# The last tile of a two-layer transformer kernel: its MLP in halves of the compared columns, and its output products spread over its last heads

## The chip, the cores and the metric

The kernel runs on one core of one Trainium2 chip. The metric is the device time of one execution in microseconds. Before the change the median of three executions is 759.44 us (758.34 to 761.36).

## What is computed

Two layers work on one sequence of 1024 rows of 256 values. Layer 0 is a Mamba-2 mixer and a mixture of experts; the change does not touch it. Layer 1 is attention with 16 heads of 128 over 4 key heads, a gate on its output, and then an MLP whose hidden values are pruned two out of four. The part that matters here is this:

```python
qkv = x @ w_qkv.T                      # attention: q, gate, k, v
...
out = out * jax.nn.sigmoid(gate)
return out @ w_o.T                     # "wo"
...
h = jax.nn.silu(x @ w_gate) * (x @ w_up)          # "gu", 1024 columns
g = h.reshape(B, S, I // 4, 4)
_, idx = jax.lax.top_k(jnp.abs(g), 2)             # keep the 2 largest of each 4 neighbours
h_sparse = (g * mask).reshape(B, S, I)            # "sparse"
return h_sparse @ w_down                          # "down"
...
x = x + ga * attention(layernorm(x));  x = x + gb * mlp(layernorm(x))
```

## The kernel before

The sequence is cut into 8 tiles of 128 rows, tile 0 to tile 7 (`LAST` in the change), and layer 1 walks through 128 heads, n = 16 * tile + head. No scheduler is at work: `layer1_steps` makes a list of steps, one per head, and each of the five engines goes through the same list in its own program order. At step n an engine does its part of the heads (scores four heads ahead, exponential three ahead, the low half of the probabilities two ahead, values of head n itself), and then the pieces that the hand-written table `BESIDE` names for this head. A piece is a tuple such as `("gu", -1, 2)`: gate or up product number 2, of the tile one before that of the head. "A" and "B" are both VectorE (DVE), in this order within the step.

`values(n)` on PE needs the probabilities of head n turned by a DMA transpose, which SyncE issues from a wait on DVE's low half. `gated(i, g)` on DVE multiplies the gate into the four heads of group g and frees the PSUM slot O0 of that group. `("wo", i, g)` on PE is the output product of group g, 4 matmuls of 128x256 in f32; the four groups add up in one PSUM bank. Then, for tile i: `att` adds it to x (DVE), `stats`, `rstd` (GpSimd, POOL), `norm`, `h4T` is turned on PE, modulated on ScalarE (ACT) and split in two f16 halves on POOL (`h4_split`); `gu` 0 to 3 are four banks of 512 columns on PE (even: gate, odd: up), with a tanh on ACT and two multiplications on DVE; `abs` on ACT; `sparse` 0, 1 and 2 on DVE: three comparisons, four sums of them, four masking products; `hsT` 0 and 1 turn the pruned values on PE and copy them on ACT; `down` is 8 matmuls of 128x256 in f32 on PE and two operations on DVE; `store` writes the tile out.

The w_gate and w_up columns are laid out so that the four neighbours of a group of four lie 256 columns apart (j = 0 to 3, g = 0 to 255), which lets DVE compare whole blocks. Bank c // 2 of `gu` holds two of the four j for all 256 g.

After head 127 the heads are over but tiles 6 and 7 are not. In the kernel before the list simply runs on for 32 more steps, of which only the `BESIDE` pieces are left, in the order of that table: all of tile 7's `wo` first, then `hsT` of tile 6, `h4T` of tile 7, `down` of tile 6, `gu` of tile 7 and so on.

Every PSUM bank has a slot name (M0 to M2, S0, S1, O0, X0, X1); `layer1_jobs` gives each PE piece its slot, in turn. `claim` waits until the last user of the slot is drained, `landed` and `taken` wait for a job's fill and drain.

Of the kernel before, what the change touches and what calls it, by code (L numbers as in the profile page):

```python
# [222 lines left out]
def layer1_jobs(steps):  # L223
    jobs = []
    turns = 0
    for n, works in steps:
        if n is not None and live(n + S_AHEAD):
            jobs.append((("S", *head(n + S_AHEAD)), f"S{(n + S_AHEAD) % 2}"))
        for at, work in enumerate(works.get("PE", ())):
            slots = ALL_SLOTS if n is None and at < 12 else WIDE_SLOTS if n in WIDE else MAIN_SLOTS  # L230
            if work[0] == "wo" and work[2]:
                continue
            jobs.append((work[:2] if work[0] == "wo" else work, slots[turns % len(slots)]))
            turns += 1
# [4 lines left out]


def build(nc, consts_d, tables_d, vectors_d, x_d, W_in_d, W_out_d, Wg_d, W1_d, W3_d, W2_d, sw1_d,
# [4 lines left out]
    with ctx:  # L246
# [398 lines left out]
        def _(pe):  # L645
# [294 lines left out]
            def beside_pe(work):  # L940
# [33 lines left out]
                elif kind == "gu":  # L974
# [5 lines left out]
                    ps = claim(work).rearrange("p (j g) -> p j g", j=2)  # L980
                    for k in range(KD):
                        for a, b in PAIRS:
                            last = mm(ps, h4T[:, a, k, :], w_gu[:, c % 2, b, k, c // 2 * 2:c // 2 * 2 + 2, :],
                                      k == 0 and (a, b) == PAIRS[0], k == KD - 1 and (a, b) == PAIRS[-1])
# [28 lines left out]
        def _(eng):  # L1013
# [183 lines left out]
            def beside_act(work):  # L1197
# [67 lines left out]
                elif kind == "ffn":  # L1265
                    part, (hi, _) = ffn_part(i)
                    eng.wait_ge(ffn_full[i % 2], 16 * (i // 2 + 1))
                    ac(hi, part, ACT.Copy, scale=W_SCALE).then_inc(ffn_hi, 1)
                elif kind == "abs":
                    taken(eng, ("gu", i, 3))  # L1270
                    ac(tb[:, :], sg[:, :], ACT.Abs).then_inc(gu_abs, 1)
                elif kind == "hsT":
                    g = rest[0]
                    if i:
                        landed(eng, ("down", i - 1))
                    landed(eng, work)
                    ac(hsT[:, 4 * g:4 * g + 4, :], ps.rearrange("p (h t) -> p h t", h=4), ACT.Copy).then_inc(is_drained(work), 1)
# [12 lines left out]
        def _(eng):  # L1290
# [352 lines left out]
            def beside_dve(work):  # L1643
# [76 lines left out]
                elif kind == "sparse":  # L1720


                    size = tb[:, :].rearrange("p (j g) -> p j g", j=4)
                    next1, next2, next3 = cmp_w[:, 2:5, :], cmp_w[:, 5:7, :], cmp_w[:, 7, :]
                    if rest[0] == 0:
                        eng.wait_ge(gu_abs, i + 1)
                        if i:
# [4 lines left out]
                    elif rest[0] == 1:  # L1732
                        own()
                        mark(tt(cmp_w[:, 0:2, :], next1[:, 0:2, :], next2, ALU.add))
# [2 lines left out]
                        ends, middle = cmp_w[:, 0:7:6, :], cmp_w[:, 1:6:4, :]
                        mark(tt(ends, ends, next3.unsqueeze(1).to_broadcast([P, 2, D]), ALU.add))
# [252 lines left out]
```

## Time and profile before

| | |
|---|---|
| median of 3 executions | 759.44 us |
| lowest, highest | 758.34, 761.36 us |
| the profiled execution: own time | 759.59 us |
| its span in the trace | 757.8 us |
| mean granted TensorE clock | 0.95 |

The trace shows one execution. Its own time is 1.79 us more than its span, which runs from the first instruction to the last. The last DVE operation ends at 754.99 us; what follows is the write of the last tile and the end of the program. PE's instruction ends are modelled by the profiler, and each f32 matmul shows as two records. In the timeline a row can stand for several neighbouring instructions (x96); its duration is that of the whole row.

### The profile page before, as it was taken

The numbers are of one execution on the slowest core, as the hardware profiler recorded it, in microseconds if no ns is written. First come the engines' busy times: TensorE is split into PE (matmuls) and PEld (weight loads), VectorE is DVE, ScalarE is ACT, GpSimd is POOL, SyncE is SP. The second block draws the span as 40 slices with busy tenths as digits, with TensorE's granted clock in tenths as the row PEclk, the third lists the DMA queues.
The fourth block names the chain that finished last, engine by engine and source line by source line (L and its number), as shares of the span: only waits on it lengthen the run. The fifth ranks groups of instructions, "written<-read, shape, count | busy, mean of one in ns | idle before, by whom it ended". The sixth has DMA issues, their size and how long they took to land.

```text
span 757.8 us, 14813 instructions
## 1 busy us (share of the span) xinstructions
PE 666.0 (88%) x5082; PEld 475.9 (63%) x5082; DVE 565.1 (75%) x1210; ACT 448.0 (59%) x1213; POOL 308.6 (41%) x395
## 2 busy tenths in 40 slices
PE   5999998998777768789989899999999999999884
PEld 4546666687335546457667567667767776777653
DVE  4687776747356885888888779888888997987633
ACT  2765552343237666775766675866868677678321
POOL 2005775600576445546455437336533732310000
PEclk9989999699988989999999999999999999999997
DMA  9202800834224544444444544665656565775600
GB/s 319 81 0 84 305 1 27 262 128 145 64 51 103 132 116 103 97 84 75 98 102 85 105 91 98 125 100 96 135 111 126 121 136 120 136 146 129 111 7 8
DMA packets 220459, 82.67 MB, mean 109 GB/s; under 512 B 197377, under 2 KB 214629, under 8 KB 220384
## 3 DMA queue, kind: packets, MB, share of 16 engines
q1 hardware_dynamic: 218464, 78.62, 44.9%
q0 software_dynamic: 768, 2.06, 0.9%
q10 hardware_dynamic: 1152, 1.05, 0.4%
q8 instruction: 41, 0.67, 0.4%
q14 instruction: 34, 0.28, 0.1%
HBM read 29.30 MB, written 4.19 MB: 44 GB/s over the span
## 4 chain that ended last, share of the span: by engine, by line
PE 43%; DVE 17%; issue 11%; POOL 9%; ACT 9%; DMA 8%; SPq 3%; ACTq 0%; DVEq 0%; POOLq 0%
PE psum L657 41%; DMA arena<-arena 5%; DVE arena L1624 2%; ACT arena L1183 2%; DVE arena L1633 2%; DVE arena L1682 1%; SPq L623 1%; DMA arena<-dtb 1%; ACT arena L1194 1%; POOL arena L1919 1%; DVE arena L1692 1%; DVE arena L1641 1%; DMA x<-in_x 1%; ACT arena L1244 1%; POOL arena L1793 1%
## 5 line engine op out<-in xcount | busy, mean ns | idle before, releaser
L657 PE MATMUL psum<-arena 128*128 128x128 f16 (+6 forms) x4598 | 617.5, 293 | 64.1 <-ACT arena L1183 19.2
L657 PEld LDWEIGHTS psum<-arena 128*128 128x128 f16 (+2 forms) x4598 | 420.4, 122 | 231.0 <-issue 72.8
L1194 ACT ACTIVATE arena<-arena 128x128 f16<-128x128 f32 (+7 forms) x128 | 99.5, 777 | 109.6 <-DVE arena L1629 85.3
L1633 DVE SCALAR_TENSOR_TENSOR arena<-arena 128x128 f16<-128x128 f32 (+7 forms) x128 | 114.2, 893 | 38.0 <-ACT arena L1194 36.9
L1624 DVE TENSOR_REDUCE arena<-psum 128x1 f32<-128x128 f32 (+7 forms) x128 | 94.8, 741 | 17.6 <-PE psum L657 17.5
L1183 ACT ACTIVATE arena<-psum,arena 128x128 f32<-128x128 f32 (+7 forms) x128 | 94.2, 736 | 12.8 <-DVE arena L1624 12.6
L1791 POOL TENSOR_SCALAR ln_t<-ln_mv 128x1 f32<-128x1 f32 (+1 forms) x28 | 7.6, 272 | 96.4 <-DVE ln_mv L1315 95.2
L1244 ACT ACTIVATE arena<-psum 128x128 f32<-128x128 f32 x160 | 41.6, 275 | 6.9 <-PE psum L657 6.8
L1924 POOL TENSOR_TENSOR dtb<-arena,route 128x512 f16<-128x512 f32 x21 | 24.9, 1187 | 47.4 <-ACT route L1252 47.4
L1919 POOL TENSOR_TENSOR arena<-arena 128x512 f32<-128x512 f32 x24 | 38.6, 1608 | 10.2 <-DVE arena L1682 9.7
L1793 POOL TENSOR_TENSOR arena<-arena,half_neg 128x4 f32<-128x4 f32 x40 | 41.0, 1026 | 3.3
L1924 POOL TENSOR_TENSOR dtb<-g_row,route 128x512 f16<-128x512 f32 x16 | 18.8, 1176 | 46.2 <-ACT route L1252 46.2
L1692 DVE SCALAR_TENSOR_TENSOR arena<-arena 128x128 f32<-128x128 f32 x96 | 29.8, 370 | 7.8 <-issue 5.3
L1791 POOL TENSOR_SCALAR arena<-arena 128x4 f32<-128x4 f32 x40 | 8.2, 205 | 61.4 <-ACT arena L1244 61.3
L1244 ACT ACTIVATION_READ_ACCUMULATOR arena<-psum 128x1 f32 x160 | 33.1, 207 | 0.0
L1147 ACT ACTIVATE arena<-arena 128x512 f16<-128x512 f32 x20 | 11.7, 623 | 32.3 <-DVE arena L1570 22.5
L657 PE MATMUL psum<-mask_h,ident_h 128*128 128x128 bf16 x128 | 28.7, 224 | 0.0
L1188 ACT ACTIVATE arena<-arena 128x1 f32<-128x1 f32 x128 | 26.0, 203 | 4.2
L1870 POOL DMA_INDIRECT arena<-expert_outputs,slot_u x8 | 8.3, 1039 | 47.9 <-DVE arena L1590 46.2
L1359 DVE SCALAR_TENSOR_TENSOR arena<-arena,vectors 128x512 f32<-128x512 f32 x30 | 22.5, 768 | 7.2 <-ACT arena L1046 6.5
L1682 DVE TENSOR_TENSOR arena<-psum,arena 128x512 f32<-128x512 f32 x40 | 27.2, 679 | 0.0
L1919 POOL TENSOR_TENSOR g_row<-g_row,arena 128x512 f32<-128x512 f32 x16 | 23.6, 1474 | 6.9 <-DVE arena L1682 6.7
(194 smaller groups left out, 815.3 us busy)
## 6 DMA issues: line engine op xcount, KB each, us to landing
arena<-in_W SPq DMA_DIRECT2D x16, 352.0 KB, 6.8
arena<-in_wqkv SPq DMA_DIRECT2D x20, 256.0 KB, 2.9
arena<-arena SPq DMA_TRANSPOSE x134, 3.2
arena<-in_W SPq DMA_DIRECT2D x8, 256.0 KB, 4.8
arena<-in_wo SPq DMA_DIRECT2D x8, 256.0 KB, 3.0
arena<-in_wmod SPq DMA_DIRECT2D x3, 512.0 KB, 5.7
arena<-in_W_in SPq DMA_DIRECT2D x1, 1156.0 KB, 9.7
x<-in_x SPq DMA_DIRECT2D x2, 512.0 KB, 5.8
```

The source lines that it names most:

```text
L657: return nc.tensor.matmul(out, lhsT=lhsT, rhs=rhs, start=start, stop=stop)
L1183: ac(pr[:, n % 2, 0:keys(n)], bank(("S", i, h))[:, 0:keys(n)], ACT.Exp, bias=nmax[:, n % 4:n % 4 + 1], accum_out=rsum[:, n % 4:n % 4 + 1]) ...
L1188: ac(rsum_sc[:, n % 4:n % 4 + 1], rsum[:, n % 4:n % 4 + 1], ACT.Copy, scale=1.0 / P_SCALE).then_inc(rsum_scaled, 1)
L1194: ac(ph[:, n % 2, 0:keys(n)], pr[:, n % 2, 0:keys(n)], ACT.Copy, scale=rinv[:, n % 4:n % 4 + 1]).then_inc(p_hi, 1)
L1244: last = ac(rope_of(r_no, 1)[:, a, :], ps[:, a * P:(a + 1) * P], ACT.Square, accum_out=q_ss[:, r_no % 2, a:a + 1])
L1624: nc.vector.reduce_max(nmax[:, n % 4:n % 4 + 1], bank(("S", i, h))[:, 0:keys(n)], AX_X, negate=True).then_inc(maxed, 1)
L1633: stt(ph[:, n % 2, keys(n):2 * keys(n)], pr[:, n % 2, 0:keys(n)], rinv[:, n % 4:n % 4 + 1], ph[:, n % 2, 0:keys(n)], ALU.mult, ALU.subtrac ...
L1682: tt(t2.rearrange("p h (r d) -> p h r d", r=2), by_head(ps).rearrange("p h (r d) -> p h r d", r=2)[:, :, ::-1, :], table(rope_S[:, qk, :]) ...
L1692: last = stt(t[:, a, :], t[:, a, :], q_rs[:, b, a:a + 1], rope_E[:, qk, :], ALU.mult, ALU.add)
L1793: return tt(out, tmp, half_neg[:, 0:n], ALU.pow)
L1919: tt(t1, t1, t2, ALU.add).then_inc(rope_sum, 1)
L1924: tt(lo, rope_of(r_no, 0), hi, ALU.subtract).then_inc(qk_lo, 1)
```

## The change

Steps of heads 0 to 124 are as before. Output products of tile 7's groups 0, 1 and 2 go in steps 13, 14 and 15 of its own heads, each just ahead of `values` of that step, and their sum holds slot M2 from then on. The 32 steps after head 127 are replaced by one step, `TAIL`, with an order of its own for each engine. In it `gu` of tile 7 works on all four j of half the g: banks 0 and 1 are gate and up of g 0 to 127, banks 2 and 3 those of g 128 to 255. So `abs`, `sparse`, `hsT` and `down` of tile 7 each come in two halves. The halves' comparison results and turned values lie in the buffer of the turned probabilities (`cmp_last`, `hsT_last`), and S0 and S1 serve as further slots.

```diff
+BEFORE_LAST, LAST = NT - 2, NT - 1
+LAST_WO = {13: 0, 14: 1, 15: 2}
+TAIL = {
+    "PE": [("wo", LAST, 3), ("h4T", LAST), ("hsT", BEFORE_LAST, 0), ("hsT", BEFORE_LAST, 1), ("gu", LAST, 0), ("gu", LAST, 1),
+           ("gu", LAST, 2), ("gu", LAST, 3), ("down", BEFORE_LAST), ("hsT", LAST, 0), ("down", LAST, 0), ("hsT", LAST, 1),
+           ("down", LAST, 1)],
+    "ACT": [("h4T", LAST), ("hsT", BEFORE_LAST, 0), ("hsT", BEFORE_LAST, 1), ("gu", LAST, 0), ("abs", LAST, 0), ("gu", LAST, 2),
+            ("abs", LAST, 1), ("hsT", LAST, 0), ("hsT", LAST, 1)],
+    "A": [("sparse", BEFORE_LAST, 1), ("att", LAST), ("stats", "ln4", LAST), ("norm", "ln4", LAST), ("sparse", BEFORE_LAST, 2),
+          ("gu", LAST, 0), ("gu", LAST, 1), ("gu", LAST, 2), ("sparse", LAST, 0, 0), ("gu", LAST, 3), ("sparse", LAST, 1, 0),
+          ("sparse", LAST, 2, 0), ("down", BEFORE_LAST), ("sparse", LAST, 0, 1), ("sparse", LAST, 1, 1), ("sparse", LAST, 2, 1),
+          ("down", LAST)],
+    "POOL": [("rstd", "ln4", LAST), ("h4T", LAST)],
+    "SP": [("store", BEFORE_LAST), ("store", LAST)],
+}
...
-    for n in range(-S_AHEAD, NHEADS + 2 * HQ):
+    for n in range(-S_AHEAD, NHEADS):
...
+        if t == LAST and h in LAST_WO:
+            works["PE"] = works.get("PE", []) + [("wo", LAST, LAST_WO[h])]
...
+    steps.append((NHEADS, TAIL))
...
+            if n is not None and n >= NHEADS + min(LAST_WO) - HQ:
+                slots = ("M2",) if work[0] == "wo" else ("M0", "M1") if n < NHEADS else ("M0", "M1", "S0", "S1")
...
+        cmp_last = PT_words[:, 0:T].bitcast(BF16).rearrange("p (v c g) -> p v c g", v=2, c=8)
+        hsT_last = PT_words[:, T:2 * T].rearrange("p (k t) -> p k t", k=FF // P)
...
+                            if i == LAST:
+                                part = w_gu[:, c % 2, b, k, :, c // 2 * P:(c // 2 + 1) * P]
...
+                elif kind == "down" and i == LAST:
+                    half = rest[0]
+                    taken(pe, ("hsT", i, half))
+                    ps = bank(work[:2]) if half else claim(work[:2])
+                    for j in range(4):
+                        last = mm(ps[:, 0:D], hsT_last[:, 4 * half + j, :], wdown[:, 2 * j + half, :], half + j == 0,
+                                  half == 1 and j == 3)
...
+                elif kind == "abs" and i == LAST:
+                    cols = slice(rest[0] * 512, rest[0] * 512 + 512)
+                    taken(eng, ("gu", i, 2 * rest[0] + 1))
+                    ac(tb[:, cols], sg[:, cols], ACT.Abs).then_inc(gu_abs, 1)
...
-                    size = tb[:, :].rearrange("p (j g) -> p j g", j=4)
-                    next1, next2, next3 = cmp_w[:, 2:5, :], cmp_w[:, 5:7, :], cmp_w[:, 7, :]
+                    half = rest[1] if i == LAST else 0
+                    compared = cmp_last[:, half] if i == LAST else cmp_w
+                    width = P if i == LAST else D
+                    at = half * 512
+                    size = tb[:, at:at + 4 * width].rearrange("p (j g) -> p j g", j=4)
+                    next1, next2, next3 = compared[:, 2:5, :], compared[:, 5:7, :], compared[:, 7, :]
```

PE around the end of the heads, before. The rows of 128x128 are `values` of heads 124 to 127 and the last gate product; those of 128x256 are `wo` of tile 7 (L657 is the helper that issues every matmul):

```order
L657 MATMUL psum<-arena 128x512 x6
L657 MATMUL psum<-arena 128x128 x120
L657 MATMUL psum<-arena 128x256 x16
L992 MATMUL psum<-consts,arena 128x128 x8
L956 MATMUL psum<-consts,arena 128x128 x2
```

The same place in the changed kernel (the helper is L682 there), up to `wo`'s group 3:

```order
L682 MATMUL psum<-arena 128x512 x6
L682 MATMUL psum<-arena 128x128 x48
L682 MATMUL psum<-arena 128x256 x4
L682 MATMUL psum<-arena 128x128 x24
L682 MATMUL psum<-arena 128x256 x4
L682 MATMUL psum<-arena 128x128 x24
L682 MATMUL psum<-arena 128x256 x4
L682 MATMUL psum<-arena 128x128 x24
L682 MATMUL psum<-arena 128x256 x4
```

Three of the four groups of `wo` have moved ahead of `values` of heads 125, 126 and 127, one each.

PE behind that, before, from `hsT` of tile 6 (L992) and `h4T` (L956) on: `down` of tile 6, `gu`, `hsT` and `down` of tile 7:

```order
L992 MATMUL psum<-consts,arena 128x128 x8
L956 MATMUL psum<-consts,arena 128x128 x2
L657 MATMUL psum<-arena 128x256 x8
L657 MATMUL psum<-arena 128x512 x24
L992 MATMUL psum<-consts,arena 128x128 x8
L657 MATMUL psum<-arena 128x256 x8
```

And in the changed kernel, from `h4T` (L981) and `hsT` of tile 6 (L1019) on:

```order
L981 MATMUL psum<-consts,arena 128x128 x2
L1019 MATMUL psum<-consts,arena 128x128 x8
L682 MATMUL psum<-arena 128x512 x24
L682 MATMUL psum<-arena 128x256 x8
L1019 MATMUL psum<-consts,arena 128x128 x4
L682 MATMUL psum<-arena 128x256 x4
L1019 MATMUL psum<-consts,arena 128x128 x4
L682 MATMUL psum<-arena 128x256 x4
```

`h4T` has passed `hsT` of tile 6, `down` of tile 6 has gone behind all of `gu`, and tile 7's `hsT` and `down` alternate by halves.

DVE at the end, before: the last `gu` product of tile 7 (L1719), `sparse` 0 (L1729 to L1731), 1 (L1734 to L1739) and 2 (L1744), and `down`:

```order
L1719 TENSOR_TENSOR arena<-arena,psum 128x512 [waits drained_M0,filled_M1]
L1729 TENSOR_TENSOR arena<-arena 128x768 [waits filled_M0,gu_abs]
L1730 TENSOR_TENSOR arena<-arena 128x512
L1731 TENSOR_TENSOR arena<-arena 128x256
L1734 TENSOR_TENSOR arena<-arena 128x512 [waits dve]
L1735 TENSOR_TENSOR arena<-arena 128x512
L1738 TENSOR_TENSOR arena<-arena 128x2x256 [waits dve]
L1739 TENSOR_TENSOR arena<-arena 128x2x256
L1744 SCALAR_TENSOR_TENSOR arena<-arena 128x256 [waits dve]
L1744 SCALAR_TENSOR_TENSOR arena<-arena 128x256 x3
L1751 SCALAR_TENSOR_TENSOR xtmp<-psum,g_row 128x256 [waits x_out,x_att,filled_M1]
L1753 TENSOR_TENSOR x<-x,xtmp 128x256 [waits drained_M1]
```

In the changed kernel, from `gu` 2 of tile 7 (L1758) to `down` of tile 6 (L1797):

```order
L1758 SCALAR_TENSOR_TENSOR arena<-arena,psum 128x512 [waits filled_S1,gu_tanh,filled_S0]
L1775 TENSOR_TENSOR arena<-arena 128x384 [waits gu_abs]
L1776 TENSOR_TENSOR arena<-arena 128x256
L1777 TENSOR_TENSOR arena<-arena 128x128
L1761 TENSOR_TENSOR arena<-arena,psum 128x512 [waits drained_S0,filled_S1]
L1780 TENSOR_TENSOR arena<-arena 128x256 [waits dve]
L1781 TENSOR_TENSOR arena<-arena 128x256
L1784 TENSOR_TENSOR arena<-arena 128x2x128 [waits dve]
L1785 TENSOR_TENSOR arena<-arena 128x2x128
L1790 SCALAR_TENSOR_TENSOR arena<-arena 128x128 [waits dve]
L1790 SCALAR_TENSOR_TENSOR arena<-arena 128x128 x3
L1797 SCALAR_TENSOR_TENSOR xtmp<-psum,g_row 128x256 [waits x_out,x_att,filled_M0]
```

Each of the eleven pruning operations has half the columns. The first half of them now surrounds the last `gu` product, `down` of tile 6 follows, and the second half of `sparse` and `down` of tile 7 stand behind it.

## Rows read from the trace of the kernel before

**Rows 1.** The page: PE's busy time; granted clock of TensorE in 40 slices.

```profile
PE 666.0 (88%) x5082; PEld 475.9 (63%) x5082; DVE 565.1 (75%) x1210; ACT 448.0 (59%) x1213; POOL 308.6 (41%) x395
...
PEclk9989999699988989999999999999999999999997
```

**Rows 2.** Chain that ended last, from 715 us: start us, us, what.

```profile
728.22 9.05 PE psum L657 x34
...
748.42 5.66 PE psum L657 x16
```

**Rows 3.** Timeline, last heads: start us, us, engine, line, operation, [idle before <-releaser].

```profile
708.63 5.53 PE L657 MATMUL psum<-arena 128*128 128x128 f16 x96 [1.07 <-DVE arena L1641]
...
716.20 8.50 PE L657 MATMUL psum<-arena 128*128 128x128 f16 x56 [2.03 <-DMA arena<-arena]
717.82 0.69 DVE L1641 SCALAR_TENSOR_TENSOR arena<-arena,psum 128x512 f32<-128x512 f32 x1 [2.77 <-PE psum L657]
718.43 0.42 DVE L1734 TENSOR_TENSOR arena<-arena 128x512 bf16<-128x512 bf16 x1
...
720.01 1.43 DVE L1744 SCALAR_TENSOR_TENSOR arena<-arena 128x256 f32<-128x256 bf16 x4
...
724.54 1.03 PE L992 MATMUL psum<-consts,arena 128*128 128x128 f32 x8
724.74 0.42 DVE L1705 TENSOR_TENSOR xtmp<-psum,g_row 128x256 f32<-128x256 f32 x1 [3.29 <-PE psum L657]
...
727.78 0.44 PE L956 MATMUL psum<-consts,arena 128*128 128x128 f32 x2 [2.21 <-DVE arena L1321]
...
729.93 0.67 POOL L1927 TENSOR_TENSOR arena<-consts,arena 128x256 f16<-128x256 f32 x1 [2.71 <-ACT consts L1226]
```

**Rows 4.** Instructions by shape on PE, 717.7 to 724.6 us.

```profile
L657 PE MATMUL psum<-arena 128*128 128x256 f32 x32 | 7.2, 380 | 0.0
```

**Rows 5.** Instructions by shape on PE, 733.4 to 738.8 us.

```profile
L657 PE MATMUL psum<-arena 128*128 128x512 f16 x24 | 5.3, 378 | 0.0
```

**Rows 6.** Timeline of the tail, 733 us to the end.

```profile
733.41 0.42 DVE L1751 SCALAR_TENSOR_TENSOR xtmp<-psum,g_row 128x256 f32<-128x256 f32 x1 [5.68 <-PE psum L657]
...
734.76 0.60 ACT L1264 ACTIVATE arena<-psum 128x512 f32<-128x512 f32 x1 [4.91 <-PE psum L657]
735.45 0.69 DVE L1716 SCALAR_TENSOR_TENSOR arena<-arena,psum 128x512 f32<-128x512 f32 x1 [1.16 <-ACT arena L1264]
736.25 0.69 DVE L1719 TENSOR_TENSOR arena<-arena,psum 128x512 f32<-128x512 f32 x1
...
740.64 0.96 DVE L1729 TENSOR_TENSOR arena<-arena 128x768 bf16<-128x768 f32 x1 [1.12 <-ACT arena L1271]
741.52 0.69 DVE L1730 TENSOR_TENSOR arena<-arena 128x512 bf16<-128x512 f32 x1
742.12 0.42 DVE L1731 TENSOR_TENSOR arena<-arena 128x256 bf16<-128x256 f32 x1
742.57 0.42 DVE L1734 TENSOR_TENSOR arena<-arena 128x512 bf16<-128x512 bf16 x1
...
744.16 1.43 DVE L1744 SCALAR_TENSOR_TENSOR arena<-arena 128x256 f32<-128x256 bf16 x4
...
745.65 1.97 PE L992 MATMUL psum<-consts,arena 128*128 128x128 f32 x8 [7.10 <-DVE arena L1744]
...
754.10 0.42 DVE L1751 SCALAR_TENSOR_TENSOR xtmp<-psum,g_row 128x256 f32<-128x256 f32 x1 [8.51 <-PE psum L657]
```

**Rows 7.** Stretches of 0.5 us: busy us of PE, PEld, DVE, ACT, POOL, then PEclk.

```profile
728.00:728.50 0.50, 0.50 (x4) 0.44 (x3) 0.00 (x0) 0.16 (x1) 0.00 (x0) 0.97 0.00 0
728.50:729.00 0.50, 0.50 (x3) 0.40 (x2) 0.00 (x0) 0.50 (x2) 0.00 (x0) 0.50 0.00 0
...
731.50:732.00 0.50, 0.50 (x3) 0.42 (x2) 0.00 (x0) 0.00 (x0) 0.00 (x0) 0.62 0.00 0
...
742.00:742.50 0.50, 0.00 (x0) 0.00 (x0) 0.50 (x2) 0.00 (x0) 0.00 (x0) 0.62 0.00 0
```

More of the change, by code:

```diff
@@ L230, in layer1_jobs @@
             slots = ALL_SLOTS if n is None and at < 12 else WIDE_SLOTS if n in WIDE else MAIN_SLOTS
-            if work[0] == "wo" and work[2]:
+            if work[0] in ("wo", "down") and len(work) > 2 and work[2]:
                 continue
-            jobs.append((work[:2] if work[0] == "wo" else work, slots[turns % len(slots)]))
+            if n is not None and n >= NHEADS + min(LAST_WO) - HQ:
+                slots = ("M2",) if work[0] == "wo" else ("M0", "M1") if n < NHEADS else ("M0", "M1", "S0", "S1")
+            jobs.append((work[:2] if work[0] in ("wo", "down") else work, slots[turns % len(slots)]))
             turns += 1
@@ L979, in beside_pe @@
                     pe.wait_ge(h4_split, i + 1)
-                    ps = claim(work).rearrange("p (j g) -> p j g", j=2)
+                    ps = claim(work).rearrange("p (j g) -> p j g", j=4 if i == LAST else 2)
                     for k in range(KD):
                         for a, b in PAIRS:
-                            last = mm(ps, h4T[:, a, k, :], w_gu[:, c % 2, b, k, c // 2 * 2:c // 2 * 2 + 2, :],
-                                      k == 0 and (a, b) == PAIRS[0], k == KD - 1 and (a, b) == PAIRS[-1])
+                            part = w_gu[:, c % 2, b, k, c // 2 * 2:c // 2 * 2 + 2, :]
+                            if i == LAST:
+                                part = w_gu[:, c % 2, b, k, :, c // 2 * P:(c // 2 + 1) * P]
+                            last = mm(ps, h4T[:, a, k, :], part, k == 0 and (a, b) == PAIRS[0], k == KD - 1 and (a, b) == PAIRS[-1])
                     last.then_inc(is_filled(work), 1)
@@ L993, in beside_pe @@
                     last.then_inc(is_filled(work), 1)
+                elif kind == "down" and i == LAST:
[5 more added lines that the diff above has]
+                                  half == 1 and j == 3)
+                    if half:
+                        last.then_inc(is_filled(work[:2]), 1)
                 elif kind == "down":
@@ L1273, in beside_act @@
                     g = rest[0]
-                    if i:
+                    if i == LAST:
+                        eng.wait_ge(pv_done, NHEADS)
+                    elif i:
                         landed(eng, ("down", i - 1))
                     landed(eng, work)
-                    ac(hsT[:, 4 * g:4 * g + 4, :], ps.rearrange("p (h t) -> p h t", h=4), ACT.Copy).then_inc(is_drained(work), 1)
+                    ac(hsT_of(i)[:, 4 * g:4 * g + 4, :], ps.rearrange("p (h t) -> p h t", h=4), ACT.Copy).then_inc(is_drained(work), 1)
             for n, works in steps:
@@ L1733, in beside_dve @@
                         own()
[L1734 removed]
+                        mark(tt(compared[:, 0:2, :], next1[:, 0:2, :], next2, ALU.add))
                         mark(tt(next2, next1[:, 1:3, :], next2, ALU.add))
                         own()
[L1737 to L1738 removed]
+                        ends, middle = compared[:, 0:7:6, :], compared[:, 1:6:4, :]
+                        mark(tt(ends, ends, next3.unsqueeze(1).to_broadcast([P, 2, width]), ALU.add))
                         mark(tt(middle, middle, next1[:, 0:3:2, :], ALU.subtract))
@@ L1741, in beside_dve @@
                         own()
-                        for j, (op, at) in enumerate(((ALU.is_ge, 1.5), (ALU.is_ge, 0.5), (ALU.is_lt, 0.5), (ALU.is_lt, 1.5))):
-                            cols = sg[:, j * D:(j + 1) * D]
-                            last = stt(cols, cmp_w[:, (0, 1, 5, 6)[j], :], at, cols, op, ALU.mult)
+                        for j, (op, bound) in enumerate(((ALU.is_ge, 1.5), (ALU.is_ge, 0.5), (ALU.is_lt, 0.5), (ALU.is_lt, 1.5))):
+                            cols = sg[:, at + j * width:at + (j + 1) * width]
+                            last = stt(cols, compared[:, (0, 1, 5, 6)[j], :], bound, cols, op, ALU.mult)
                         last.then_inc(sparse_ready, 1)
```

7 lines of the change are left out of this document (4 added, 3 removed).

## Prediction

> **What bounds the kernel now.** I read the page first: PE is busy for 666.0 us of the 757.8, and only in the last of the 40 slices is its granted clock well down, at 7 tenths [rows 1]. So the change, which touches nothing before head 125, can only act on the last 50 us, and there I read the chain that ended last and the timeline. The reader should see that after head 127 nothing overlaps any more: the chain goes from engine to engine, one tile at a time.
>
> In order: PE runs 96 matmuls (`values` of 124, the last gate product, `values` of 125 and 126) from 708.63 to 714.16, then idles 2.03 us for the DMA transpose of head 127 [rows 3]. At 716.20 begin 24 matmuls for head 127 (at 5.53/96 each: 1.38 us, to 717.58) and `wo`, to 724.70 [rows 3]. DVE adds it from 724.74, `h4T` is on PE at 727.78, and POOL delivers the split at 730.60 [rows 3]. By then PE has begun `down` of tile 6, and the chain has it and `gu` as one piece from 728.22 [rows 2]; DVE gets `down` at 733.41 and ACT the first `gu` bank at 734.76 [rows 6], so `gu` starts near 733.37 and is held up by `down`, not by its operands. DVE prunes from 740.64 to 745.59; `hsT`, its copies and `down` follow, DVE starts the last two operations at 754.10 and ends at 754.99 [rows 6]. `down` of tile 7 takes 5.66 us for 8 matmuls [rows 2].
>
> The clock matters here. It is full through the short gaps at the end of the heads, falls at the turn to 728.5 after PE had stood 2.21 us before `h4T` [rows 3, 7], is back near 731.9, falls again at 742.1 in the long idle stretch before `hsT` [rows 6, 7], and is still low for most of the last `down`. Price of a step at either level: `wo`'s 32 records (16 matmuls) took 7.2 us at full clock, 0.445 us per matmul or 1.78 us per four [rows 4]; the last `down` shows 2.83 us per four, mostly low [rows 2]. Eight transposes take 1.03 us high and 1.97 us low [rows 3, 6]. A `gu` bank is 5.3/4 = 1.33 us high [rows 5] and twice that low.
>
> **The change, part by part.** All times are against the profiled execution, 759.59 us, which lies 0.15 us above the median of the runs shown; the step from the last DVE operation to its end stays as it is, since the last store is the same.
>
> *1. Output products among the heads.* `wo` groups 0 to 2 cost 3 x 1.78 = 5.34 us, and only 2.03 us of it falls in the wait for the transpose. That transpose waits for `values` of head 124 and DVE's low half, both ahead of everything moved, so it lands where it did. `values` of 127 starts at 708.63 + 5.53 + 5.34 = 719.50 and ends at 720.88. Now a wait becomes visible which three groups of `wo` used to cover: the last group needs slot O0 freed by DVE's `gated`, 0.24 us to its start and 0.69 us for it [rows 3]. The last group runs from 721.85 to 723.63, against 724.70: **gain 1.07 us**. Nothing queues behind the moved groups except `values`, whose only reader is `gated`. DVE fits `sparse` 1 of tile 6 (1.58 us [rows 3]) between `gated` and `att`, ending at about 723.3, just in time.
>
> *2. `h4T` and `gu` ahead of `down` of tile 6.* Same chain to `h4T`: 3.08 us after `wo`, so 726.71, and the split 2.82 us later [rows 3], 729.53. DVE does `sparse` 2 of tile 6 only after the norm (1.43 us, to about 728.1), then PE has 8 transposes, 1.03 to 1.97 us, to between 729.2 and 730.1. I take 729.9 for the start of `gu`, since PE stands more than before (3.1 us, then 1.0 us) and the clock will fall. **Gain 3.5 us** on 733.37. The copies of `hsT` go between on ACT, free then.
>
> *3. `gu` with a low clock at first.* Before, `gu` came after the clock had risen. Now its first bank, perhaps two, falls where the clock is low. With the clock back where it was (731.9) the first bank is done near 732.2 instead of 734.72: **1.0 us of the gain is given back**. `down` of tile 6 is behind `gu`: 732.2 + 3 x 1.33 + 3.56 = 739.8.
>
> *4. DVE from there.* Tanh at 732.25, DVE 0.69 later, second product 0.80 after that [rows 6], done 734.43. ACT does half an `abs`, then the tanh of bank 2 (0.60 each [rows 6], to 735.7), and DVE's product of it ends at 736.4. From here DVE has no wait. Price of half a pruning: the whole is 4.95 us. A 256-column f32 operation takes 0.42 and one of 768 takes 0.96 [rows 6], so 1.05 ns a column; 384, 256 and 128 columns fewer save 0.80 in all. A bf16 sum of 512 costs as much as 256 in f32, so four of them save 0.13 each, and four masking products 0.13 each: 1.88 in all. Half a pruning is 3.07 us, two are 6.14, **1.2 more than before**, all of it the fixed part of eleven more instructions. No narrower operation of these kinds is in the rows. The bound below is this price; the bound above has every half operation but the first stay at the 0.35 us start to start that 0.42 operations show, about 4.2 us a half. I take the lower: from 768 to 256 columns the time is linear. So: first half with the last `gu` product (0.60) inside ends at 736.35 + 3.07 + 0.60 = 740.0, `down` of tile 6 takes 0.89 (to 740.9; PE delivered it at 739.8), the second half ends at 744.0, against 745.59: 1.6 us ahead.
>
> *5. The last half.* While DVE prunes the second half, PE and ACT finish `hsT` 0 and `down` half 0. What is left after 744.0 was 9.4 us before (745.59 to 754.99). High clock: 0.56 for four transposes with their release, 0.65 copy, 1.83 for four matmuls, 0.91 on DVE: 3.95, end at 747.9. Low clock: half 0 (740.0 + 1.0 + 0.7 + 2.83 = 744.5) holds PE 0.5 us longer, then 1.0, 0.65, 2.85, 0.91: end at 749.9. Gain in all: **7.1 us (high) or 5.1 us (low)**.
>
> Which? PE's pauses before the last `down` are now 0.4 to 2 us instead of 7.1, which speaks for high, but its work between them is thin, and ahead of the fall at 728.5 stood a pause of 2.21 us [rows 3, 7]. I take the middle, a little toward low: 5.9 us, 759.59 - 5.9 = **753.7 us**. The two prices stand for themselves; the Trainium skill, "TensorE: Matmul & The Clock Gate", Part 1, says that half rate is the default and that only sustained activity releases it; the rows agree in that the clock was low for most of a `down` that came after idleness, and by that rule alone the sum would be the low one, 754.5.
>
> Against halving speaks the skill's "VectorE: DVE Perf Modes", the section on the TRN2 errata: each operation on SBUF pays a fixed latency, so many small tiles pay it many times, and at least 512 columns are advised. By its 151 cycles per f32 operation, an estimate, eleven more cost 1.7 us instead of 1.2; back-to-back starts of 0.35 for 0.42 us operations show here that part of it overlaps.
>
> **Rivals.**
> *A. The clock stays up through the tail.* Then `gu` starts at 729.55, its first bank is done 1.3 us earlier, and the end is the high one: gain 8.4, **751.2 us**. For it: PE's longest pause is 3.1 us, where it was 7.1. Against: the fall at 728.5 had a pause of 2.21 us before it.
> *B. The halves cost DVE more than linear.* The bound above adds 2 x 1.15: gain 3.6, **756.0 us**; the same if the moved `wo` gains nothing and the clock is low throughout the end.
> *C. The clock stays low to the end, and `down` of tile 6 becomes the wait.* In DVE's queue it stands ahead of the second half of the pruning. `gu` from 730.1 at the low clock takes 10.6 us, `down` 5.66: it lands at 746.4 instead of 739.8, and DVE waits. Then 0.89 + 3.07 + 5.4 us: 755.8, 0.8 later than now, **760.4 us**, slower. It decides once `down` lands past 740.0, us for us, and turns to a loss beyond 745.6. Against it: in [rows 7] the clock came back at 731.9, while PE was busy with `down`.
> *D. The reordering does not shorten the path*, because the end was set by something I don't see (a store, a code load): **759.4 us**. Against it, the chain has no piece of that kind.
>
> **How the numbers follow.** Forecast (gain 4.9 to 7.3, 752.3 to 754.7): 0.60. A 0.12, B 0.17, C 0.04, D 0.07. The range reaches up to B and down to A: 751.3 to 756.2, with the high end for B and the low one for most of A; it leaves out C, D and the rims. Within 0.5% is what a measurement of this kernel can tell from no change, 3.8 us, so 755.6 is the threshold: the forecast and A are faster, and B for two thirds; C and D are the same, C partly slower. Faster 0.84, same 0.13, slower 0.03.
>
> **What would show it.** PE's idle before `values` of 127 is gone, and a gap of about 1 us stands before `wo`'s last group. `att` starts near 723.7 and `gu` near 729.9, its first bank at half clock. `down` of tile 6 follows `gu` without a pause. DVE runs from about 735.7 to 744.0 without a wait over 0.3 us. The last pause of DVE before `down` of tile 7 is 3.1 to 5 us instead of 8.51. I am wrong if DVE waits for `down` of tile 6, if half a pruning takes over 3.6 us, or if `values` of 127 waits beyond 719.5.

## The result, and the profile after

| | before | changed |
|---|---|---|
| first comparison: median of 4 executions | 759.09 us | 752.13 us (748.71 to 754.39) |
| ratio, 95% interval | | 0.9891 (0.9852 to 0.9929) |
| second comparison (12 executions of the changed kernel) | 760.86 us | 754.86 us (749.59 to 757.12) |
| ratio, 95% interval | | 0.9927 (0.9903 to 0.9951) |
| third comparison (6 executions) | 761.78 us | 753.48 us (748.75 to 756.38) |
| ratio, 95% interval | | 0.9878 (0.9841 to 0.9914) |
| the profiled execution: own time, span | 759.59, 757.8 us | 754.39, 752.6 us |

The kernel is faster. Each ratio is against executions of the kernel before that were made beside it, and is not the quotient of the two medians. Weighted by the inverse squares of their intervals' widths the three ratios give 0.991, some 7 us; I forecast 5.9 us (753.7 us), and the first ratio times the 759.44 us of the forecast is 751.2 us, just below the range, which began at 751.3.

```profile
span 752.6 us, 14824 instructions
...
PEclk9989999699998989999999989999999999999999
```

The last slice of the granted clock, 7 before [rows 1], is now 9. The comparison of the two profiled executions needs care: `gated` of group 2, an operation ahead of everything that the change moves, starts at 707.90 us before and at 710.18 us after. So I measure a *tail*: from that operation's start to the end of the last DVE operation. It was 754.99 - 707.90 = 47.09 us and is 750.47 - 710.18 = 40.29 us: **6.80 us less**. Two further profiles of the changed kernel give 40.18 and 39.87 us; of the kernel before there is this one profile alone.

The timeline of the changed kernel around the end of the heads, in the columns of [rows 3]:

```profile
710.18 0.68 DVE L1683 SCALAR_TENSOR_TENSOR arena<-arena,psum 128x512 f32<-128x512 f32 x1
...
710.92 12.24 PE L682 MATMUL psum<-arena 128*128 128x128 f16 x144 [1.07 <-DVE arena L1683]
...
723.27 0.69 DVE L1683 SCALAR_TENSOR_TENSOR arena<-arena,psum 128x512 f32<-128x512 f32 x1 [5.93 <-PE psum L682]
...
724.01 2.00 PE L682 MATMUL psum<-arena 128*128 128x256 f32 x8 [0.86 <-DVE arena L1683]
...
726.05 0.42 DVE L1747 TENSOR_TENSOR xtmp<-psum,g_row 128x256 f32<-128x256 f32 x1 [0.62 <-PE psum L682]
...
728.96 1.43 DVE L1790 SCALAR_TENSOR_TENSOR arena<-arena 128x256 f32<-128x256 bf16 x4
...
729.10 0.44 PE L981 MATMUL psum<-consts,arena 128*128 128x128 f32 x2 [3.09 <-DVE arena L1363]
...
731.24 0.68 POOL L1973 TENSOR_TENSOR arena<-consts,arena 128x256 f16<-128x256 f32 x1 [2.71 <-ACT consts L1262]
...
731.97 10.05 PE L682 MATMUL psum<-arena 128*128 128x512 f16 x40
```

PE no longer waits for the transpose of head 127: 144 records without a pause, to 723.16. `gated` of group 3 is 723.27, the last group of `wo` (8 records) follows at 724.01 after 0.86 us in which nothing covers it. In offsets from `gated` of group 2: addition of `wo` at 15.87 (before 16.84 [rows 3]), `h4T` at 18.92 (before 19.88), `gu` at 21.79 where it was near 25.5. The last part of tile 6's pruning (728.96) has moved behind the norm. The granted clock there, in the columns of [rows 7]:

```profile
730.50:731.00 0.50, 0.50 (x5) 0.50 (x6) 0.00 (x0) 0.50 (x2) 0.00 (x0) 1.00 0.00 0
731.00:731.50 0.50, 0.50 (x5) 0.50 (x3) 0.00 (x0) 0.47 (x2) 0.26 (x1) 0.52 0.00 0
...
734.00:734.50 0.50, 0.50 (x3) 0.17 (x2) 0.00 (x0) 0.00 (x0) 0.00 (x0) 0.57 0.00 0
```

It falls at 731.0 and is back at 734.4, so nearly all of the first `gu` bank is at 1.2 GHz: from 731.97 to the tanh at 734.74. Then, in the columns of [rows 6]:

```profile
734.74 0.60 ACT L1300 ACTIVATE arena<-psum 128x512 f32<-128x512 f32 x1 [2.14 <-PE psum L682]
...
738.75 0.55 DVE L1775 TENSOR_TENSOR arena<-arena 128x384 bf16<-128x384 f32 x1
...
740.35 0.28 DVE L1780 TENSOR_TENSOR arena<-arena 128x256 bf16<-128x256 bf16 x1
...
741.40 0.90 DVE L1790 SCALAR_TENSOR_TENSOR arena<-arena 128x128 f32<-128x128 bf16 x4
742.22 0.42 DVE L1797 SCALAR_TENSOR_TENSOR xtmp<-psum,g_row 128x256 f32<-128x256 f32 x1
...
743.01 0.55 DVE L1775 TENSOR_TENSOR arena<-arena 128x384 bf16<-128x384 f32 x1
...
745.19 0.90 DVE L1790 SCALAR_TENSOR_TENSOR arena<-arena 128x128 f32<-128x128 bf16 x4
...
746.15 0.66 PE L1019 MATMUL psum<-consts,arena 128*128 128x128 f32 x4 [0.39 <-DVE arena L1790]
...
747.55 2.00 PE L682 MATMUL psum<-arena 128*128 128x256 f32 x8 [0.75 <-ACT arena L1319]
749.58 0.43 DVE L1797 SCALAR_TENSOR_TENSOR xtmp<-psum,g_row 128x256 f32<-128x256 f32 x1 [3.49 <-PE psum L682]
```

```profile
746.00:752.00 6.00, 2.65 (x12) 1.85 (x12) 0.94 (x3) 0.60 (x1) 0.00 (x0) 1.00 0.06 22
```

The reader should compare three things with [rows 6]. The halves of the pruning take 2.95 us (738.75 to 742.30, less the 0.60 us of the `gu` product inside) and 3.08 us (743.01 to 746.09). DVE never waits between 738.14 and 746.09. And the last transposes, 4 in 0.66 us, and the last four matmuls, 8 records in 2.00 us, are at 2.4 GHz (granted clock 1.00 from 746 us on), where before eight transposes took 1.97 us and eight matmuls 5.66 us [rows 2, 6].

### The profile page after: what moved, and what is told of

Same layout as the page of the kernel before. It is cut to its first block, busy times and chain, and to the rows that moved or that the text cites. A ratio compares the mean times of both kernels' runs of the same rounds, so it can differ in the third digit from the quotient of the medians.

```text
span 752.6 us, 14824 instructions
## 1 busy us (share of the span) xinstructions
PE 662.1 (88%) x5082; PEld 472.5 (63%) x5082; DVE 566.4 (75%) x1221; ACT 448.4 (60%) x1214; POOL 308.6 (41%) x395
## 4 chain that ended last, share of the span: by engine, by line
PE 43%; DVE 17%; issue 11%; DMA 10%; ACT 9%; POOL 7%; SPq 3%; ACTq 0%; DVEq 0%; POOLq 0%
PE psum L682 41%; DMA arena<-arena 6%; DVE arena L1666 2%; ACT arena L1219 2%; DVE arena L1724 2%; DVE arena L1675 1%; SPq L648 1%; DMA arena<-dtb 1%; POOL arena L1965 1%; ACT arena L1230 1%; DVE arena L1734 1%; DVE arena L1683 1%; DMA x<-in_x 1%; SPq L637 1%; ACT arena L1280 1%
## 5 line engine op out<-in xcount | busy, mean ns | idle before, releaser
L682 PE MATMUL psum<-arena 128*128 128x128 f16 (+6 forms) x4598 | 613.4, 292 | 67.4 <-ACT arena L1219 20.6
L682 PEld LDWEIGHTS psum<-arena 128*128 128x128 f16 (+2 forms) x4598 | 417.8, 122 | 233.1 <-issue 72.9
L1970 POOL TENSOR_TENSOR dtb<-g_row,route 128x512 f16<-128x512 f32 x16 | 18.8, 1178 | 48.4 <-ACT route L1288 48.4
L1734 DVE SCALAR_TENSOR_TENSOR arena<-arena 128x128 f32<-128x128 f32 x96 | 29.8, 371 | 8.2 <-issue 5.7
L682 PE MATMUL psum<-mask_h,ident_h 128*128 128x128 bf16 x128 | 28.7, 224 | 0.0
```

Of the source, the lines that this page charges most:

```text
L682: return nc.tensor.matmul(out, lhsT=lhsT, rhs=rhs, start=start, stop=stop)
L1734: last = stt(t[:, a, :], t[:, a, :], q_rs[:, b, a:a + 1], rope_E[:, qk, :], ALU.mult, ALU.add)
L1970: tt(lo, rope_of(r_no, 0), hi, ALU.subtract).then_inc(qk_lo, 1)
```

## The experiments

Each tail below is from one profiled execution; the change's own three agree within 0.42 us. Experiments 2, 3 and 5 were measured beside the second comparison, with the same 760.86 us before; experiments 4, 6, 7 and 8 beside a fourth set of executions of the kernel before, with a median of 762.25 us.

**1. The changed kernel again.** No edit.

> The changed kernel as it is, for more executions. I read each profile by the length of its tail: from the start of DVE's gated multiplication of group 2 of the last tile (the row of 0.68 us just ahead of the reciprocal of head 127) to the end of the last DVE operation. Before it is 47.09 us, in the changed kernel 40.29. Theory: the change acts in the tail alone, and what scatters by several us from execution to execution lies ahead of it, in heads whose program is the same. Then the tail is 40.3 again within 0.3, while the time of that point itself moves by up to 3 us, and the ratio comes near 1 - 6.8/759 = 0.991. Rival: the change also shortens something ahead of the last heads; then the ratio stays near 0.989 or under it with a narrower interval, and the point ahead of the tail comes earlier than 707.9 us in the profile.

Measured: 754.86 against 760.86 us, ratio 0.9927 (0.9903 to 0.9951), tail 40.18 us, `gated` at 708.91 us. The third comparison: 0.9878, tail 39.87 us, `gated` at 709.10. Over the twelve profiled executions of this study that point, whose program is the same in all, lies between 706.13 and 712.00 us; in that of before it is 707.90, one of the two earliest. So the tail repeats within half a us, while the heads ahead of it scatter by almost as much as the change brings. The half us has one place: the tanh of the first `gu` bank comes 24.56, 24.44 and 24.14 us after `gated`, and from it to the end, which I call the *rest*, the three profiles show 15.73, 15.74 and 15.73 us. Before, that tanh comes at 26.86 and the rest is 20.23 us, so the 6.8 us are 2.3 ahead of it and 4.5 behind it. Whether the change also moves something ahead of the tail isn't settled: the mean of the three tails (40.11) gives 7.0 us, which lies inside all three intervals (5.4 to 11.2, 3.7 to 7.4 and 6.5 to 12.1 us).

**2. The output products alone.**

```diff
 TAIL = {
-    "PE": [("wo", LAST, 3), ("h4T", LAST), ("hsT", BEFORE_LAST, 0), ("hsT", BEFORE_LAST, 1), ("gu", LAST, 0), ...
+    "PE": [("wo", LAST, 3), ("hsT", BEFORE_LAST, 0), ("hsT", BEFORE_LAST, 1), ("h4T", LAST), ("down", BEFORE_LAST),
+           ("gu", LAST, 0), ("gu", LAST, 1), ("gu", LAST, 2), ("gu", LAST, 3), ("hsT", LAST, 0), ("hsT", LAST, 1), ("down", LAST)],
```

The other engines likewise, all of tile 7 whole.

> Only the first part of the change: output products of groups 0 to 2 among the last heads; all that follows in the order of before and in whole tiles. Theory of my sum: wo ends 1.0 us earlier, but DVE has both remaining parts of tile 6's pruning (3.0 us after gated) ahead of its addition, which are no longer covered, so the norm starts no earlier than before: tail 47.0 us, gain 0.1. Rival, that the gain of 1.0 us belongs to the moved products by themselves: tail 46.1.

Measured: ratio 0.9995 (0.9971 to 1.0019), tail 46.20 us. The timeline of this kernel (L1744 adds `wo`, L1787 is the last part of tile 6's pruning):

```profile
709.61 0.68 DVE L1680 SCALAR_TENSOR_TENSOR arena<-arena,psum 128x512 f32<-128x512 f32 x1
...
724.90 1.43 DVE L1787 SCALAR_TENSOR_TENSOR arena<-arena 128x256 f32<-128x256 bf16 x4
726.24 0.42 DVE L1744 TENSOR_TENSOR xtmp<-psum,g_row 128x256 f32<-128x256 f32 x1
...
734.58 0.60 ACT L1297 ACTIVATE arena<-psum 128x512 f32<-128x512 f32 x1 [3.24 <-PE psum L681]
...
748.24 6.66 PE L681 MATMUL psum<-arena 128*128 128x256 f32 x16 [0.79 <-issue]
```

The addition comes 16.63 us after `gated`, 0.2 earlier than before, since the pruning at 724.90 stands ahead of it: the mechanism that I expected, and no gain of 1.0. The tail is nevertheless 0.9 us shorter, as long as the rival said (46.1), but not for the rival's reason: here the clock stayed up through `down` of tile 6 (tanh at 24.97 instead of 26.86), and nearly all of the last `down` was at the low clock (6.66 us instead of 5.66, rest 21.23 us). So two kernels whose tails differ only in the place of `wo` stand 1.7 us apart in one piece and 1.0 us the other way in another by the moments at which the clock fell and rose. The 47.09 us of the kernel before, known from one profile, may be off by as much as that; the whole times don't hang on it.

**3. The new order without the halves.**

```diff
-    "A": [... ("gu", LAST, 2), ("sparse", LAST, 0, 0), ("gu", LAST, 3), ("sparse", LAST, 1, 0),
-          ("sparse", LAST, 2, 0), ("down", BEFORE_LAST), ("sparse", LAST, 0, 1), ("sparse", LAST, 1, 1), ("sparse", LAST, 2, 1),
+    "A": [... ("gu", LAST, 2), ("gu", LAST, 3), ("sparse", LAST, 0), ("sparse", LAST, 1), ("sparse", LAST, 2),
+          ("down", BEFORE_LAST), ("down", LAST)],
...
-        cmp_last = PT_words[:, 0:T].bitcast(BF16).rearrange("p (v c g) -> p v c g", v=2, c=8)
+        cmp_last = PT_words[:, 0:T].bitcast(BF16).rearrange("p (c g) -> p c g", c=8)
...
-                            if i == LAST:
-                                part = w_gu[:, c % 2, b, k, :, c // 2 * P:(c // 2 + 1) * P]
```

> The changed kernel without its halves: products moved and the new order of the tail, but the last tile's gate and up products, absolute values, pruning, turning and down products whole, with its own buffers; down of tile 6 on DVE stands behind the pruning. Theory (halves are worth what they take from behind the pruning, less 1.2 us of extra instructions): tail 41.8 us if TensorE's clock stays high, 44.8 if it falls in the pause of 3.6 us before the last transposes; so the halves bring 1.5 or, with the clock, 4.5 us. Rival: halves bring nothing by themselves and order does all of it: 40.3 us.

Measured: ratio 0.9997 (0.9971 to 1.0022), tail 45.34 us: the case with the low clock. Order and moved products together bring 1.8 us of tail, which the whole time doesn't tell from nothing. Its last transposes and matmuls, and the granted clock in PE's pause ahead of them:

```profile
733.17 0.60 ACT L1296 ACTIVATE arena<-psum 128x512 f32<-128x512 f32 x1 [1.25 <-PE psum L680]
...
744.07 1.97 PE L1015 MATMUL psum<-consts,arena 128*128 128x128 f32 x8 [3.64 <-DVE arena L1786]
...
746.83 6.59 PE L680 MATMUL psum<-arena 128*128 128x256 f32 x16 [0.79 <-issue]
```

```profile
742.00:742.50 0.50, 0.00 (x0) 0.00 (x0) 0.50 (x2) 0.00 (x0) 0.00 (x0) 0.97 0.00 0
742.50:743.00 0.50, 0.00 (x0) 0.00 (x0) 0.47 (x3) 0.00 (x0) 0.00 (x0) 0.50 0.00 0
```

Eight transposes in 1.97 us, eight matmuls in 6.59, after a pause of 3.64 us in which the clock fell.

**4. The same, with the pause filled.**

```diff
-           ("gu", LAST, 2), ("gu", LAST, 3), ("down", BEFORE_LAST), ("hsT", LAST, 0), ("hsT", LAST, 1), ("down", LAST)],
+           ("gu", LAST, 2), ("gu", LAST, 3), ("down", BEFORE_LAST), ("fill", LAST, 15), ("hsT", LAST, 0), ("hsT", LAST, 1),
+           ("fill", LAST, 2), ("down", LAST)],
...
+                elif kind == "fill":
+                    taken(pe, ("S", LAST, HQ - 1))
+                    for _ in range(rest[0]):
+                        mm(psum[:, BANK_OF["X1"], :].rearrange("p (j g) -> p j g", j=4), w_gu[:, 0, 0, 0, 0, 0:P],
+                           w_gu[:, 0, 0, 0, :, 0:P])
```

> The kernel with the new order but whole tiles (order_whole, tail 45.34 us), with 15 matmuls on constants into an unused bank between down of tile 6 and the last transposes, where PE stands for 3.64 us, and 2 more ahead of the last down; nobody reads them. Theory: of the 5.05 us that lie between order_whole and the changed kernel, most is TensorE's clock, which falls in that pause and doubles eight transposes and eight matmuls. With the clock held up the tail is about 41.8 us, and the halves by themselves are worth some 1.5 us. Rival: the halves are worth it by overlap and the clock plays no part: 45.3 us again.

Measured: ratio 0.9914 (0.9891 to 0.9937), tail 42.12 us.

```profile
734.84 0.60 ACT L1303 ACTIVATE arena<-psum 128x512 f32<-128x512 f32 x1 [2.45 <-PE psum L682]
...
745.78 1.10 PE L1022 MATMUL psum<-consts,arena 128*128 128x128 f32 x8 [0.37 <-DVE arena L1793]
...
747.72 3.71 PE L682 MATMUL psum<-arena 128*128 128x256 f32 x16 [0.41 <-issue]
```

```profile
742.00:746.00 4.00, 3.63 (x18) 1.54 (x17) 3.90 (x11) 0.00 (x0) 0.00 (x0) 1.00 0.00 0
```

The granted clock stays at 1.00 where it fell in experiment 3, and the same instructions now take 1.10 and 3.71 us. The tail is 3.2 us shorter, though the first `gu` bank was ready later here (734.84, 24.62 us after `gated` at 710.22) than in experiment 3 (733.17, 24.17 us after `gated` at 709.00). The rest, from that tanh on, shows it without this: 21.17 us whole at the low clock, 17.50 whole with the pause filled, 15.73 in halves. So of 5.4 us that halving brings behind the tanh, 3.7 are the clock and 1.8 the halves themselves. This is the experiment that decides what the change lives on.

**5. PE's pause around `h4T` filled in the changed kernel.**

```diff
-    "PE": [("wo", LAST, 3), ("h4T", LAST), ("hsT", BEFORE_LAST, 0),
+    "PE": [("wo", LAST, 3), ("fill", LAST, 12), ("h4T", LAST), ("fill", LAST, 3), ("hsT", BEFORE_LAST, 0),
```

> The changed kernel with 12 matmuls of 128x512 in f16 on constants into an unused PSUM bank in PE's pause of 3.1 us ahead of h4T and 3 more behind h4T; their results are read by nobody. Theory: the first gate product takes 2.68 us in the trace since the clock fell in that pause; kept busy, PE does it in 1.33 us and the tail is 38.9 us, the whole gain of 1.35 us passing through to the end. Rival: DVE and ACT set the pace behind it, or the fillers get into the way of h4T: 40.3 us or more.

Measured: ratio 0.9913 (0.9880 to 0.9946), 752.49 us, tail 39.10 us.

```profile
706.13 0.68 DVE L1690 SCALAR_TENSOR_TENSOR arena<-arena,psum 128x512 f32<-128x512 f32 x1
...
725.05 0.44 PE L983 MATMUL psum<-consts,arena 128*128 128x128 f32 x2 [0.47 <-DVE arena L1370]
...
727.92 8.86 PE L684 MATMUL psum<-arena 128*128 128x512 f16 x40 [0.43 <-POOL arena L1980]
729.49 0.60 ACT L1307 ACTIVATE arena<-psum 128x512 f32<-128x512 f32 x1 [1.26 <-PE psum L684]
```

```profile
727.00:734.00 7.00, 6.57 (x33) 3.41 (x32) 2.48 (x5) 2.92 (x6) 0.67 (x1) 1.00 0.00 0
```

`h4T` is 18.92 us after `gated`, as without the fillers; the granted clock stays at 1.00, and the first `gu` bank is done 1.57 us after its start instead of 2.77. Of these 1.20 us the tail gets 0.8 to 1.2, depending on which of the change's own tails it is held against. The rest is 15.74 us, as in the change, so whatever the first bank gains passes through to the end.

**6. The change without the early output products.**

```diff
-LAST_WO = {13: 0, 14: 1, 15: 2}
+LAST_WO = {}
...
-    "PE": [("wo", LAST, 3), ("h4T", LAST),
+    "PE": [("wo", LAST, 0), ("wo", LAST, 1), ("wo", LAST, 2), ("wo", LAST, 3), ("h4T", LAST),
...
```

> The changed kernel without its first part: all four groups of output products behind the last head, the rest as in the change. Theory: the addition of the output product comes as late as before, 16.84 us after gated instead of 15.87, and all behind it shifts: tail 41.25 us. Rival, that the moved products only matter together with a busy PE: 40.3 us.

Measured: ratio 0.9911 (0.9881 to 0.9940), tail 41.13 us.

```profile
709.16 0.68 DVE L1683 SCALAR_TENSOR_TENSOR arena<-arena,psum 128x512 f32<-128x512 f32 x1
...
717.48 8.50 PE L682 MATMUL psum<-arena 128*128 128x128 f16 x56 [2.05 <-DMA arena<-arena]
...
726.02 0.42 DVE L1747 TENSOR_TENSOR xtmp<-psum,g_row 128x256 f32<-128x256 f32 x1 [4.76 <-PE psum L682]
```

The wait for the transpose is back (56 records behind it), the addition comes at 16.86 us. With the rest of the change in place the first part is worth 1 us; by itself (experiment 2) 0.2 us, since there the pruning of tile 6 stands in the way.

**7. Two groups early instead of three.**

```diff
-LAST_WO = {13: 0, 14: 1, 15: 2}
+LAST_WO = {13: 0, 14: 1}
...
-    "PE": [("wo", LAST, 3), ("h4T", LAST),
+    "PE": [("wo", LAST, 2), ("wo", LAST, 3), ("h4T", LAST),
```

> The changed kernel with only groups 0 and 1 of the output products among the heads, group 2 ahead of group 3 behind the last head. Theory: the wait for the last transpose (2.03 us) takes less than two groups (3.56 us), and group 2 behind the last head hides the 0.9 us in which PE waits for gated; the output product is added 14.9 us after gated instead of 15.87, tail 39.3 us. Rival: gated is late with the values anyway, nothing is hidden: 40.3 us.

Measured: ratio 0.9880 (0.9863 to 0.9896), tail 39.02 us.

```profile
723.91 0.42 DVE L1747 TENSOR_TENSOR xtmp<-psum,g_row 128x256 f32<-128x256 f32 x1 [1.29 <-PE psum L682]
```

The addition is 14.75 us after `gated` (at 709.16) instead of 15.87. Ahead of `values` of head 127 the third group only put them off; placed behind them it covers the 0.86 us in which PE waited for `gated` of group 3.

**8. DVE's `down` of tile 6 last.**

```diff
-          ("sparse", LAST, 2, 0), ("down", BEFORE_LAST), ("sparse", LAST, 0, 1), ("sparse", LAST, 1, 1), ("sparse", LAST, 2, 1),
+          ("sparse", LAST, 2, 0), ("sparse", LAST, 0, 1), ("sparse", LAST, 1, 1), ("sparse", LAST, 2, 1), ("down", BEFORE_LAST),
```

> The changed kernel with DVE's down of tile 6 behind the second half of the pruning instead of ahead of it. Theory: the second half ends 0.8 us earlier, but PE is then still in half 0 of down, so the last transposes come only 0.4 us earlier: tail 39.9 us. Rival: the full 0.8 us, 39.5 us.

Measured: ratio 0.9895 (0.9871 to 0.9919), tail 39.55 us.

```profile
736.42 0.60 ACT L1300 ACTIVATE arena<-psum 128x512 f32<-128x512 f32 x1 [1.60 <-PE psum L682]
...
746.08 0.90 DVE L1790 SCALAR_TENSOR_TENSOR arena<-arena 128x128 f32<-128x128 bf16 x4
746.89 0.42 DVE L1797 SCALAR_TENSOR_TENSOR xtmp<-psum,g_row 128x256 f32<-128x256 f32 x1
...
747.28 0.60 PE L1019 MATMUL psum<-consts,arena 128*128 128x128 f32 x4
...
748.62 2.00 PE L682 MATMUL psum<-arena 128*128 128x256 f32 x8 [0.75 <-ACT arena L1319]
750.65 0.42 DVE L1797 SCALAR_TENSOR_TENSOR xtmp<-psum,g_row 128x256 f32<-128x256 f32 x1 [2.88 <-PE psum L682]
```

DVE ends the second half at 746.98 and PE starts the last transposes only at 747.28, when half 0 of `down` is through: this wait of 0.3 us is the one that I named. Of the 0.8 us taken off DVE 0.3 to 0.7 arrive in the tail, by which of the change's own tails it is held against. The rest, from the tanh at 736.42 to the end at 751.55, says it closer: 15.13 us against 15.73, so 0.6 us arrive, between the 0.4 of my theory and the 0.8 of the rival.

**9. All three edits together** (of experiments 5, 7 and 8).

> The changed kernel with the three edits that each shortened its tail: two groups of output products early instead of three (39.02 us by itself), matmuls on constants in PE's pause around h4T (39.10), DVE's down of tile 6 last (39.55). Theory: they lie in different pieces of the chain, so their gains of 1.2, 1.1 and 0.7 us on 40.2 add up to a tail of 37.2 us. Rival: they share a limit, the DMA transpose or DVE, and the best of them is all there is: 38.5 us or more.

Measured: 748.88 us against 761.78 before, ratio 0.9823 (0.9791 to 0.9854), tail 37.36 us; beside it the changed kernel with 0.9878.

```profile
723.65 0.42 DVE L1754 TENSOR_TENSOR xtmp<-psum,g_row 128x256 f32<-128x256 f32 x1 [1.29 <-PE psum L684]
...
729.56 8.86 PE L684 MATMUL psum<-arena 128*128 128x512 f16 x40 [0.43 <-POOL arena L1980]
...
742.00 0.60 PE L1026 MATMUL psum<-consts,arena 128*128 128x128 f32 x4
...
743.35 1.99 PE L684 MATMUL psum<-arena 128*128 128x256 f32 x8 [0.75 <-ACT arena L1326]
```

The gains add up: addition at 14.75 us after `gated` (708.90), all of `gu` at the high clock, last transposes right behind `down` half 0. By its tail it is 9.7 us faster than before and 2.5 to 2.9 us faster than the change. The tail's 9.7 us would be a ratio of 0.987, and the interval ends at 0.9854: the measured gain is larger than the tail accounts for. Scatter ahead of the tail may be the cause; it is not shown.

> The changed kernel once more, beside all3 on the same chip. Tail 40.2 us again; all3 should then be faster by 3.0 us, 0.4%, at the edge of what the executions resolve.

Measured: 753.48 us, ratio 0.9878 (0.9841 to 0.9914), tail 39.87 us. The two ratios stand 0.55% apart, 4 us, and their intervals overlap a little.

## Why the prediction was wrong in size

All offsets are from `gated` of group 2 (707.90 before, 710.18 after).

| step | forecast | measured |
|---|---|---|
| 1. `wo` added | 15.8 | 15.87 |
| 2. `h4T` on PE | 18.8 | 18.92 |
| 2. `gu` starts | 22.0 | 21.79 |
| 3. first bank done (tanh) | 24.35 | 24.56 |
| 4. first half pruned, `down` of tile 6 on DVE | 32.1 | 32.04 |
| 4. second half pruned | 36.1 | 35.91 |
| 5. end, high clock / low clock | 40.0 / 42.0 | 40.29 |

Steps 1 to 4 held within about 0.2 us. The price of half a pruning, the one with bounds 3.07 and 4.2 us, is 2.95 and 3.08, so rival B is out. C is out too, though by little: PE was through with `down` of tile 6 at 742.02, 0.20 us before DVE came to it. The wait that I said would become visible is there, 0.86 us. Step 2's fall of the clock happened, and experiment 5 shows its price: up to 1.2 us, where step 3 had 1.0. The figure of rival A, 751.2 us, is the one that the first ratio gives, but by luck: A has the clock up throughout, and it fell ahead of `gu` in all three profiles of the change. Only A's end, at the high clock, came true; its whole condition holds in experiment 5, whose tail is 8.0 us shorter than before, where A had 8.4. What I didn't say is that step 1's gain needs the new order: experiment 2 shows that the moved products bring the addition forward by 0.2 us where the order stays. I also misread [rows 1]: the last slice is not the only one in which the clock is well down, the eighth stands at 6 tenths. It does so after the change too, far ahead of the tail, so nothing in the sum hung on it.

**The step that failed is the choice at the end of step 5.** I had two ends, 7.1 us and 5.1 us, by the clock in the last half, and took "the middle, a little toward low": 5.9. The high clock is what happened, in all three profiles of the change, in experiments 5 to 9 too: the last matmuls are 2.00 us per four each time. The high price itself was a little small: what follows the pruning took 4.38 us instead of my 3.95 (the four transposes with their release 0.81 us instead of 0.56, the four matmuls 2.03 to DVE's start instead of 1.83), and the pruning ended 0.2 us ahead of the forecast, so 6.8 us instead of 7.1. Experiments 3 and 4 show the mechanism by itself: with whole tiles PE pauses for 3.64 us, the clock falls, and the same eight transposes and eight matmuls take 8.56 us; busy through the pause, 4.81. In the changed kernel PE's pauses between `down` of tile 6 and the end are at most 0.75 us. I had written that they would be 0.4 to 2 us and leaned to low because of the one fall after a pause of 2.21 us.

In experiment 4, with PE busy through the pause, the granted clock stayed at 1.00 and the last eight matmuls took 3.71 us instead of 6.59. The Trainium skill, "TensorE: Matmul & The Clock Gate", Part 1, says that half rate is the default and activity releases it; these two runs agree with it. I had read from it the low price, "754.5", where in fact the clock was high through the whole last half. The same page of the Trainium skill, in its section "HAM oscillation", describes bursts of matmuls with a wait between them that start at the low clock each time; the last transposes of experiment 3 agree (1.97 us for eight), the last half of the changed kernel, with pauses of at most 0.75 us, does not show it. The Trainium skill, "VectorE: DVE Perf Modes", the section on the TRN2 errata, says that each operation pays a fixed part, and the trace agrees: 256 columns of bf16 take 0.28 us at 740.35, where 512 took 0.42 [rows 6]. But the halves together took 6.03 us against 4.95 whole, 1.1 us more, near the rows' 1.2 and not the 1.7 that I had estimated from that page.

**The range** missed for a second reason. I built it from the terms of the tail, 751.3 to 756.2, and left out the scatter of what lies ahead: the first comparison had four executions of the changed kernel over 5.7 us, and its ratio has an interval of 5.9 us. Their median, 752.13 us, lies inside the range; the ratio's figure, 751.2, lies 0.1 us under it. The tail's 6.8 us gives 752.8 us against the profiled 759.59, inside the range. The first ratio lies 1.6 us beyond the tail's figure, within that scatter, and the other two comparisons lie on either side of it. What stays open is whether some of the 7 us comes from ahead of the tail: no run here resolves a us there.

## What to carry to other kernels

Where the end of a kernel passes one tile from engine to engine, cutting it in halves pays twice: the engines overlap, and TensorE, whose pauses here shrank from 7.1 us to at most 0.75, kept its clock, which was worth more (3.7 us) than the overlap (1.8). Moving work into a wait pays up to the length of the wait: two groups (3.56 us) more than filled the 2.03 us, the third covered nothing and left a new wait bare. When executions scatter by as much as the effect, compare a stretch of the trace from an operation ahead of the change, and put the scatter into the range.

## What the runs showed of the hardware

Matmuls whose results nobody reads kept the granted clock at 1.00, 2.4 GHz, and shortened the work behind them (eight transposes 1.97 to 1.10 us, eight matmuls 6.59 to 3.71, tail 45.34 to 42.12 us). The granted clock's fall isn't tied to a fixed instruction: in the changed kernel the first `gu` bank (2.77 us to its tanh) was at the low clock after PE's 3.09 us pause, and in experiment 2 a pause of 1.80 us left `down` of tile 6 at the high one, where before 2.21 us did not. And a program that is the same up to its last 45 us reached that point anywhere from 706.13 to 712.00 us.
